# Attention with fp32 exponentials and values, layer-1 weights folded into the output projection, and alternated score matmuls

### Which function is being tuned?

```python
# conv attention (B=2, C=64, 16x16 pixels = 256 tokens, 4 heads of 16)
x_norm = group_norm(x, gn_w, gn_b)
q, k, v = (conv1x1(x_norm, w, b).reshape(B, 4, 16, 256) for w, b in (qw,qb), (kw,kb), (vw,vb))
attn = softmax(einsum('bhdn,bhdm->bhnm', q, k) / 4)
x = conv1x1(einsum('bhnm,bhdm->bhdn', attn, v), pw, pb) + x
t = x as tokens (2, 256, 64)
# layer 1 attention, on xc = layernorm(t); q and k have 16 channels
energy = (Wq xc)^T (Wk xc);  attn = softmax(energy)
attn = attn / (1e-6 + attn.sum(axis=1))
x_r = einsum('bcn,bnm->bcm', xc, attn)
t = t + xc + relu(batchnorm(Wt (xc - x_r) + bt))
# mixture of 8 experts, one expert a token, 64 -> 256 -> 64
h = layernorm(t);  y = expert[argmax(h gate_w + gate_b)](h) * probability
t = t + nan_to_num(y)
```

### What was edited?

The exponentials and values stay fp32, and `weighted` is four fp32 matmuls a head; the splitting copies go. The output projection has its input rows and its weights stacked over 128 partitions, and its weights also hold their product with the layer-1 weights (`layer1_folded`), so that one matmul a chunk gives the residual sum and the layer-1 projection. The layer-1 q and k stay fp32, with a second copy 32 partitions down. A head's scores alternate with the previous head's transposed scores. The lists of the engines are reordered, some DMAs and filler matmuls move or go, and the high halves of the first keys are made by VectorE.

```diff
+            sp.dma_start(vbb[:, :], row(vb).to_broadcast([P, C])).then_inc(s["d_vb"], 16)
...
             layer1_fold()
             layer1_scaled()
-            for i in range(NI - 1):
-                e_low_half(i)
+            rsqrt(0, 0)
+            shifted(0)
+            pool.wait_ge(s["s_low"], NI)
             weights_low(0)
+            rsqrt(0, 1)
+            pool.wait_ge(s["nrm_ok"], 4)
+            shifted(1)
             weights_low(1)
-            rsqrt(0, 0)
...
+                scores_T_ready(i)
                 for m in range(CPB):
-                    mm(bank[TBANK[i]][:, m * NTOK:(m + 1) * NTOK], qk[r0:r0 + C, t, 1, m * P:(m + 1) * P],
-                       qk[r0:r0 + C, t, 0, :], start=(m == 0), stop=False, skip_group_check=True)
+                    score_T_half(i, m)
+            def both_scores(i):
+                scores_ready(i)
+                scores_T_ready(i - 1)
+                for c in range(CPB):
+                    last = score_half(i, c)
+                    if c == CPB - 1:
+                        last.then_inc(s["s_ps"], 1)
+                    score_T_half(i - 1, c)
...
                 for c in range(CPB):
                     o = (c * HEADS + h) * VW
-                    for k, e in enumerate((eth, etl)):
-                        for m in range(CPB):
-                            if c == 0 and k == 1 and m == 0:
-                                pe.wait_ge(s["e_lo"], i + 1)
-                            if c == 0 and k == 1 and m == 1 and i < NI - 1:
-                                pe.wait_ge(s["e_lo2"], i + 1)
-                            last = mm(bank[AB[b]][:, o:o + VW], e[:, i % 3, m, c * P:(c + 1) * P], v16[:, b * CPB + m, h, :],
-                                      start=(k + m == 0), stop=(k + m == 2), skip_group_check=True)
+                    for m in range(CPB):
+                        last = mm(bank[AB[b]][:, o:o + VW], e32[:, i % 4, m, c * P:(c + 1) * P], v32[:, b * CPB + m, h, :],
+                                  start=(m == 0), stop=(m == CPB - 1), skip_group_check=True)
                 last.then_inc(s["pv_ok"], 1)
...
+            def layer1_folded():
+                pe.wait_ge(s["bn_Bs"], 1)
+                mm(bank[WB][0:C, P:P + OW], wvp_n[C:P, 0:C], pjw[C:P, C:PW1], start=True, stop=True).then_inc(s["w1f_ps"], 1)
...
+            def out_proj(b):
                 pe.wait_ge(s["pj_in"], 3)
+                pe.wait_ge(s["c_identb"], 3)
                 pe.wait_ge(s[("s_max", "e_ok")[b]], (NI - 1, NI)[b])
-                for c in range(CPB):
-                    mm(bank[TB[b]][:, c * C:(c + 1) * C], xp[C:P, b, c * P:(c + 1) * P], ident2[C:P, 0, :], start=(c == 0), stop=False,
-                       skip_group_check=True)
-            def residual_T(b):
-                pe.wait_ge(s["pj_in"], 3)
-                if b == 0:
-                    pe.wait_ge(s["bn_Bs"], 1)
-                    pe.wait_ge(s["w1_ok"], 1)
-                else:
-                    pe.wait_ge(s["s_max"], NI)
-                mm(bank[XB[b]][:, 0:NTOK], ident2[C:P, :, :].rearrange("p r c -> p (r c)"), xp[C:P, b, :], start=True, stop=False,
-                   skip_group_check=True)
-            def out_proj(b):
                 pe.wait_ge(s["ot_ok"], b + 1)
                 for c in range(CPB):
-                    last = mm(bank[TB[b]][:, c * C:(c + 1) * C], ot[:, b, c * P:(c + 1) * P], pwt[:, 0, :], start=False, stop=True,
-                              skip_group_check=True)
+                    last = mm(bank[TB[b]][:, c * PW1:(c + 1) * PW1], ot[:, b, c * P:(c + 1) * P], pjw[:, :], start=True, stop=True)
                 last.then_inc(s["t0_ok"], 1)
-            def out_proj_T(b):
-                pe.wait_ge(s["ot_ok"], b + 1)
-                mm(bank[XB[b]][:, 0:NTOK], pwt[:, :, :].rearrange("p r c -> p (r c)"), ot[:, b, :], start=False, stop=True,
-                   skip_group_check=True).then_inc(s["t0T_ok"], 1)
-            def layer1_proj(b):
-                pe.wait_ge(s["w1_ok"], 1)
-                pe.wait_ge(s["xs1_ok"], b + 1)
-                for c in range(CPB):
-                    for k in range(2):
-                        last = mm(bank[XB[b]][:, c * OW:(c + 1) * OW], xs1[:, b * NTOK + c * P:b * NTOK + (c + 1) * P],
-                                  w16[:, k, O_1:WALL], start=(k == 0), stop=(k == 1))
-                last.then_inc(s["p1_ps"], 1)
...
             def energy(b):
                 pe.wait_ge(s["qk1_ok"], b + 1)
                 for c in range(CPB):
-                    mm(bank[EB[b][c]][:, 0:NTOK], qk1[:, b, 0, c * P:(c + 1) * P], qk1[:, b, 1, :],
+                    r0 = 2 * DH * c
+                    mm(bank[EB[b][c]][:, 0:NTOK], qk1[r0:r0 + DH, b, 0, c * P:(c + 1) * P], qk1[r0:r0 + DH, b, 1, :],
                        start=True, stop=True).then_inc(s["en_ps"], 1)
...
             project(0, 0)
             project(0, 1)
+            value_bias()
             value_weights()
             keep_warm(W[4], 3)
             scores(0)
-            scores_T(0)
             values()
-            scores(1)
+            both_scores(1)
             layer1_weights()
-            keep_warm(2, 4)
+            keep_warm(W[2], 4)
             shift(0)
-            pe.wait_ge(s["gwc_ok"], 1)
-            scores_T(1)
             project(1, 0)
-            for step in range(1, NI):
-                if step == 1:
-                    shift(1)
-                if step + 1 < NI:
-                    scores(step + 1)
-                    scores_T(step + 1)
-                if step == 1:
-                    project(1, 1)
-                if step != 1:
-                    shift(step)
-                if step == 2:
-                    project_low()
-                if step == 5:
-                    layer1_weights_2()
-                if step >= 3:
-                    weighted(step - 3)
-            residual(0)
-            residual_T(0)
-            weighted(NI - 3)
-            keep_warm(1, 3)
+            both_scores(2)
+            shift(1)
+            project(1, 1)
+            both_scores(3)
+            shift(2)
+            project_low()
+            both_scores(4)
+            shift(3)
+            weighted(0)
+            weighted(1)
+            layer1_weights_2()
+            both_scores(5)
+            shift(4)
+            weighted(2)
+            weighted(3)
+            both_scores(6)
+            shift(5)
+            weighted(4)
             heads_T(0)
-            weighted(NI - 2)
-            residual(1)
+            layer1_folded()
+            both_scores(7)
+            shift(6)
+            weighted(5)
             out_proj(0)
-            weighted(NI - 1)
-            out_proj_T(0)
-            residual_T(1)
+            scores_T(7)
+            shift(7)
+            weighted(6)
+            keep_warm(W[3], 3)
+            weighted(7)
+            layer1_qkT(0)
             heads_T(1)
-            keep_warm(1, 3)
+            energy(0)
             out_proj(1)
-            layer1_proj(0)
-            out_proj_T(1)
+            keep_warm(W[9], 3)
+            layer1_qkT(1)
+            expert_bias(0)
             keep_warm(W[5], 3)
-            layer1_qkT(0)
-            keep_warm(W[7], 3)
-            layer1_proj(1)
-            keep_warm(W[6], 3)
-            energy(0)
-            expert_bias(0)
-            keep_warm(W[8], 3)
-            layer1_qkT(1)
-            keep_warm(W[9], 3)
             energy(1)
             column_eps(1)
...
             act.wait_ge(s["c_fill"], 1)
             a.activation(warm[:, :], mhalf[:, 0:1], ACT.Exp)
...
                 act.wait_ge(s["sT_ps"], i + 1)
-                if i >= 3:
-                    act.wait_ge(s["e_lo"], i - 2)
-                    act.wait_ge(s["e_lo2"], i - 2)
-                a.activation(e32[:, i % 3, :, :], two(bank[TBANK[i]][:, :]), ACT.Exp, scale=QSCALE).then_inc(s["e_ok"], 1)
-            def e_high(i):
-                act.wait_ge(s["e_ok"], i + 1)
-                if i >= 3:
-                    act.wait_ge(s["pv_ok"], i - 2)
-                a.activation(eth[:, i % 3, :, :], e32[:, i % 3, :, :], ACT.Copy).then_inc(s["e_hi"], 1)
+                if i >= 4:
+                    act.wait_ge(s["pv_ok"], i - 3)
+                a.activation(e32[:, i % 4, :, :], two(bank[TBANK[i]][:, :]), ACT.Exp, scale=QSCALE).then_inc(s["e_ok"], 1)
...
+            def layer1_folded():
+                act.wait_ge(s["w1f_ps"], 1)
+                a.activation(pjw[0:C, C:PW1], bank[WB][0:C, P:P + OW], ACT.Copy).then_inc(s["pj_in"], 1)
...
+            def key_high():
+                dve.wait_ge(s["mcols_ok"], 2)
+                dve.wait_ge(s["qk_ps"], 2)
+                v.tensor_scalar(qkm[:, 0, 1, :], q_or_k(0, 0, 1), lomask[:, 1:2], mcols[:, HP:HP + 1], ALU.mult, ALU.add).then_inc(s["qk_mk"], 1)
...
-                for q in range(2):
+                for q in ((1, 0) if b + hp == 0 else (0, 1)):
                     own = QB[hp][0] != QB[hp][1]
```

(210 more changed lines are left out.)

120 lines of the change are left out of this document (31 added, 89 removed).

### Where does the old version spend its time?

How to read it: one execution, slowest core, us unless ns; L and a number is a source line. 1 busy time by engine, 2 the same in 40 slices (tenths; PEclk the granted TensorE clock), 3 DMA queues, 4 the chain that set the end, 5 groups by cost and what they waited for, 6 DMA issues and landing times.

```text
span 60.5 us, 1401 instructions
## 1 busy us (share of the span) xinstructions
PE 50.4 (83%) x446; PEld 30.8 (51%) x446; DVE 44.6 (74%) x181; ACT 33.9 (56%) x85; POOL 22.1 (36%) x47
## 2 busy tenths in 40 slices
PE   2999099999979999799989499799999789994600
PEld 0314045466544767478735333594644569993100
DVE  4753877799498796986595774989778959977710
ACT  0009356844999699996658478862492392224000
POOL 5995400008864344580892409300900070000000
PEclk9999999999999999999999999999999999999755
DMA  0224200489999300000000000000000000000011
GB/s 0 67 65 115 48 1 2 33 213 195 213 207 264 70 0 0 0 5 0 0 0 0 0 11 0 0 0 0 0 0 0 0 0 16 0 0 0 0 47 40
DMA packets 4304, 2.44 MB, mean 40 GB/s; under 512 B 1778, under 2 KB 4218, under 8 KB 4298
## 3 DMA queue, kind: packets, MB, share of 16 engines
q1 hardware_dynamic: 4110, 2.33, 18.9%
q10 hardware_dynamic: 188, 0.04, 0.3%
HBM read 2.23 MB, written 0.13 MB: 39 GB/s over the span
## 4 chain that ended last, share of the span: by engine, by line
PE 40%; ACT 15%; DVE 14%; issue 14%; ACTq 6%; POOL 2%; POOLq 2%; DVEq 0%
PE bank L737 4%; PE bank L427 4%; ACT qkm L890 3%; PE bank L520 3%; ACTq L860 3%; PE bank L543 3%; PE bank L497 3%; ACT e L969 2%; PE bank L751 2%; POOL lrs L362 2%; PE bank L467 2%; ACTq L864 2%; ACT L868 2%; PE bank L599 2%; POOLq L74 2%
## 5 line engine op out<-in xcount | busy, mean ns | idle before, releaser
L427 PE MATMUL bank<-ones_bf 128*128 128x512 bf16 x42 | 13.8, 434 | 1.1 <-DVE ones_bf L1079 1.1
L357 POOL TENSOR_TENSOR etl<-e,eth 128x320 f16<-128x320 f32 (+1 forms) x7 | 5.5, 790 | 4.9 <-ACT eth L917 4.9
L1158 DVE TENSOR_REDUCE nmax<-bank 128x2 f32<-128x512 f32 x8 | 5.5, 687 | 2.4 <-PE bank L497 2.4
L397 POOL TENSOR_TENSOR w<-w,w 128x512 f16<-128x512 f32 x4 | 4.6, 1155 | 6.6 <-DVE disp L1334 4.9
L427 PEld LDWEIGHTS bank<-ones_bf 128*128 128x128 bf16 x42 | 3.9, 107 | 4.6 <-issue 2.1
L911 ACT ACTIVATE e<-bank 128x512 f32<-128x512 f32 x8 | 4.8, 605 | 1.3 <-PE bank L520 1.2
L917 ACT ACTIVATE eth<-e 128x512 f16<-128x512 f32 x8 | 5.0, 639 | 0.1
L362 POOL TENSOR_TENSOR lrs<-lve,mhalf 128x2 f32<-128x2 f32 x4 | 2.8, 712 | 5.8 <-DVE lve L1207 5.7
L1169 DVE TENSOR_TENSOR etl<-e,eth 128x192 f16<-128x192 f32 (+2 forms) x8 | 4.8, 610 | 0.2 <-ACT eth L917 0.2
L890 ACT ACTIVATE qkm<-bank,mcols,lomask 128x256 f16<-128x256 f32 x8 | 4.1, 566 | 0.7 <-PE bank L467 0.6
L868 ACT ACT_TABLE_LOAD x1 | 1.3, 1283 | 4.6 <-issue 4.6
(11 more groups left out here) (209 smaller groups left out, 125.2 us busy)
## 6 DMA issues: line engine op xcount, KB each, us to landing
w<-in_L_ffn_w_dram SPq DMA_DIRECT2D x3, 512.0 KB, 7.2
xd<-in_x_dram SPq DMA_DIRECT2D x2, 128.0 KB, 2.8
b2b<-in_L_ffn_b_dram SPq DMA_DIRECT2D x1, 160.0 KB
out_dram<-osb SPq DMA_DIRECT2D x2, 64.0 KB, 2.0
wqk_n<-in_L_conv_qw_dram SPq DMA_DIRECT2D x1, 32.0 KB, 2.4
wqk_n<-in_L_conv_kw_dram SPq DMA_DIRECT2D x1, 32.0 KB, 2.1
wvp_n<-in_L_conv_vw_dram SPq DMA_DIRECT2D x1, 32.0 KB, 3.4
vbb<-in_L_conv_vb_dram ACTq DMA_DIRECT2D x1, 32.0 KB, 3.4
```

Source lines behind the costliest of these rows:

```text
L357: g.tensor_tensor(flat(etl, i)[:, z], flat(e32, i)[:, z], flat(eth, i)[:, z], ALU.subtract).then_inc(s["e_lo2"], 1)
L397: g.tensor_tensor(w1_16[:, 1, z, :, :], w1_32[:, :].rearrange("d (e p h) -> d e h p", e=NE, h=FH)[:, z, :, :], w1_16[:, 0, z, :, :], ALU.s ...
L427: mm(bank[k][:, :], ones_bf[:, :], ones_bf[:, :].unsqueeze(1).to_broadcast([P, 4, P]), start=True, stop=True, skip_group_check=True)
L1158: v.tensor_reduce(nmax[:, i, :], two(bank[SBANK[i % 2]][:, :]), AX, ALU.max, negate=True).then_inc(s["s_max"], 1)
```

### How long did it take before?

| | |
|---|---|
| median of 2 runs | 63.49 us |
| profiled execution, its own time | 63.78 us |
| its span in the trace | 60.5 us |
| TensorE (PE) busy | 50.4 us, 83% |
| VectorE (DVE) busy | 44.6 us, 74% |
| ScalarE (ACT) busy | 33.9 us, 56% |
| GpSimd (POOL) busy | 22.1 us, 36% |
| mean granted TensorE clock | 0.969 |
| first scores, last weighted sum begin | 11.53 us, 29.14 us |
| issue of the `vbb` load on ScalarE's queue | 0.49 us, at 4.05 us |
| table load of ScalarE behind it | 1.28 us, at 4.58 us |

### What was predicted before the run?

TensorE was taken to bound the attention stage. Terms of +4.9 -1.7 -0.5 -1.5 -0.6 -2.2 = -1.6 us gave 61.9 us, 8 in 10 between 59.8 and 63.7.

### What happened to the run time?

Run time went up by 20.8%.

The changed kernel takes 78.31 us (median of 11 runs), the kernel before beside it 64.19 us (10 runs): the ratio is 1.2085, with a 95% interval of 1.198 to 1.219. The ratio compares only the faster executions of each kernel (76.61 to 76.87 us for the changed one), and so is a little less than that of the medians. The changed kernel is slower by 21%, where 61.9 us and a range of 59.8 to 63.7 were forecast. Single executions of the changed kernel lie between 76.6 and 80.3 us, with mean granted clocks of 0.70 to 0.735.

A forecast was written before the change was run, and what follows sets the result against it.

The forecast's parts named there:

- TensorE is busy for 16.91 of 17.90 us at full clock: Between first scores and last weighted sum: TensorE, not ScalarE or VectorE, bounds the stage where most of the change acts.
- fp32 sums at 0.9 us a head: Weighted sum: four fp32 matmuls replace eight f16 ones of 0.29 us, adding 0.6 us a head, 4.9 us in all.
- overlapping scores, 0.55 to 0.33 us a step: Attention scores: if those on alternate row halves overlap, each head's time falls this much, 1.5 us in all.
- the front end, 0.6 us less: Before the scores: a 0.49 us DMA issue leaves ScalarE's queue ahead of its table load; first keys masked beside queries.
- layer 1 from the second image's heads to its q/k copy, 2.2 us less: Of 5.8 us, transposed projection, f16 split, separate layer-1 projection and second split go; normalisation, transposes and copy stay.
- the last weighted sum at about 30 us: End of the attention stage: the last weighted sum was to end near where it did before.
- The strongest slower case: Row halves do not overlap, fp32 records cost 0.15 us; weighted sums add 7.3 us, kernel 65.8 us; slower given 0.1.

### Why was the prediction wrong?

**The main cause is TensorE's clock.** The forecast took every TensorE price at full clock and never asked whether the new instruction mix would keep it. The step that failed is "TensorE is busy for 16.91 of 17.90 us at full clock", carried over to a stage whose work had changed. In the changed kernel the granted clock falls from 1.00 to 0.50 (2.4 to 1.2 GHz) near 21.5 us, behind the first two heads' fp32 sums, and stays there to 55.6 us. Two heads' sums take 1.81 us ahead of the fall and 3.36 us behind it. The rest of the attention stage, where TensorE sets the time, runs at half speed, and so does layer 1: the last weighted sum starts 8.0 us later than before, layer 1 takes 3.4 us more, the rest 2.9 us more.

**It is the fp32 weighted sum that lets it fall, not idleness.** TensorE is busy 3.20 of 3.20 us ahead of the fall. In the 6.70 us before those it is busy for 6.17 us, and a variant that kept its clock there (each value column streamed three times) was busy for 6.19 us. But an fp32 matmul of the weighted sum streams 17 columns for each load of 128x128 fp32 weights, and its columns do not set its pace: with 51 columns two heads' sums take 1.82 us, as good as the 1.81 us with 17. With the fp32 sum alone put into the old kernel, its scores, order and fillers as they were, the clock fell too, and it took 75.44 us. With the sum in f16 the clock stayed at 1.00 through every weighted sum. With the fp32 sum kept but each value column streamed three times, it stayed at 1.00 through the attention stage. With 17 columns and a bf16 filler matmul of 256 columns behind each fp32 one (and six more fillers in layer 1) it stayed at 1.00 in the profiled execution as well, and ten executions took 63.16 to 65.34 us. So neither fp32 nor the number of loads is enough for the fall: it went away when TensorE streamed more columns beside the same loads. The Trainium skill, "TensorE: Matmul & The Clock Gate", section "What's actually happening", says that a gate sets the clock by how busy the array has been and that activity releases the throttle. The trace agrees in the two levels, 1.00 and 0.50. But busy time as the PE row counts it did not keep the clock, at 3.20 of 3.20 us, and there the measurement decides. The same page of the Trainium skill, section "Weight-path perf modes — Fast Weight Load (FWL) and DoubleRow", says that the faster weight load excludes fp32. The trace agrees in direction: a head's eight f16 matmuls took 0.29 us and its four fp32 ones 0.9 us.

**A second fall lay behind the first.** The change took TensorE's work and fillers out of layer 1 and left it idle for 1.33 us while the second image's q and k were scaled. With the sum in f16 the clock fell behind that, near 32.1 us, and the kernel took 63.63 us; with the copied columns it fell near 38.4 us in the profiled execution, and three of four executions took 68.1 to 68.2 us against 62.28 us for the fourth. With copies and six more fillers in that gap three of four took 62.4 to 62.5 us. So more work in the gap mostly keeps the clock: of the 14 executions with these fillers one, of 73.50 us, lost it for long (mean clock 0.795). Which of the two falls that one had, and that the idle 1.33 us itself is the cause of the second, is not shown.

**With the clock kept, the time came near the forecast, but not every term did.** The changed kernel with copies and fillers takes 62.49 us, 0.978 of the kernel before (0.963 to 0.993), against a forecast of 61.9. So the fallen clock costs 14.2 us between the fastest executions of the two (76.61 and 62.40 us). The nearness is in part luck. The profiled executions of this kernel and of the one before both span 60.5 us, and the last layer-1 exponential starts at 39.38 us in the one and 39.10 us in the other; other executions of the kernel before span 61.4 to 63.7 us. So the gain is not seen term by term. The terms:

- fp32 sums at 0.9 us a head: 0.83 to 0.91 us measured at full clock. Right, and right again that this is three times the old 0.29 us.
- overlapping scores, 0.55 to 0.33 us a step: 0.32 us. Right, and for the reason given, the different halves of the rows. That the program alternates them adds nothing: with the two heads' matmuls in blocks of two they still started in pairs and took 0.33 us.
- the front end, 0.6 us less: mis-sized. The first scores start 0.15 us sooner in the changed kernel, and between 11.35 and 11.75 us in its variants with the same front end, against 11.53 us before. The normalised input is ready 0.67 us sooner (the first projection starts at 8.71 us for 9.38), but the masked biases are now made behind it on VectorE, so ScalarE's first masked copy starts at 9.87 us in both kernels.
- layer 1 from the second image's heads to its q/k copy, 2.2 us less: 1.7 us at full clock (5.8 us before; 32.42 to 36.55 us in the profiled 62.48 us execution of the changed kernel with copies and fillers).
- behind that copy nothing was priced, but the layer-1 energies are now fp32 and take 0.70 us an image for 0.39 us. From the copy to the last exponential it is 2.8 us for 2.2 us.
- the last weighted sum at about 30 us: it starts at 30.36 us there and ends near 31.2 us, 1.2 us late. From the first scores to that end it is 19.45 us for 17.81 us, 1.6 us more where the terms gave 1.2 us; the rest is the front end (first scores at 11.74 us there).

**The other side was named wrongly as well.** The strongest slower case was priced at 65.8 us, from dearer fp32 records and no overlap. Neither happened: at full clock a head's four fp32 matmuls took 0.83 to 0.91 us and the scores overlapped. What did happen, a fall of the clock, was in no term and among no rivals.

### What carries over to other kernels?

Before an f16 matmul with few moving columns is made fp32, ask two things of it: what it will cost at full clock, and whether the clock will be kept. Here it fell with 17 columns a matmul and stayed with 51. Read the clock row of the new profile first, ahead of any busy time. A fall at one place can hide another behind it, so look again once the first is mended. More columns or a small filler beside such weight loads can cost little: here three times the columns cost nothing and 32 fillers 1.1 us. With six more in layer 1 these fillers took 13.5 us off the kernel (fastest executions, 76.61 and 63.16 us). That only brings it back to the time of before (ratio 0.994, 0.985 to 1.003); with copies in their place it is 0.978 (0.963 to 0.993) in three of four executions.

### What did the runs show that was not expected?

- The clock fell with TensorE's busy row full: 3.20 of 3.20 us ahead of the fall in the changed kernel, 16.32 of 16.50 us in the kernel before with the fp32 sum alone. A full row did not bring it back either: in the changed kernel it stayed at 0.50 for 34.1 us, from 21.5 to 55.6 us, and TensorE was busy for 17.20 of the first 17.20 us of them.
- Matmuls of two heads in different row halves overlap even when the program gives them two by two: starts at 14.53, 14.54, 14.65 and 14.66 us, alternating between the two heads. The Trainium skill, "TensorE: Matmul & The Clock Gate", section "The mechanism" of its part on packing small matmuls, tells of a reorder window for weight loads and says that matmuls start strictly in program order; the records here alternate, and for this kernel the measurement decides.
- An fp32 matmul of 17 and one of 51 columns take the same time here (1.81 and 1.82 us for eight).
